# Per-token head attention on TensorE: 32-column weights in four column groups instead of 128-column block weights

## The chip, the cores and the metric

The kernel runs on one core of one Trainium2 chip. The metric is the device time of one execution in microseconds (us), read as the median of several runs.

## The reference

The input is x (8 batches, 256 tokens, 256 channels) and a context of the same shape. Two blocks follow each other. The first is an mLSTM cell with 8 heads (a decay matrix from gates, scores of query and key, a normaliser, then a norm), added to x. The second is a feed-forward block, in which the part that changes sits. Cut to what matters:

```
h  = rmsnorm(layernorm(x))
q  = (h @ Wq + bq).reshape(b, t, 16, 16)                      # 16 heads of 16 numbers for each token
kv = ((h @ Wdown + bdown) @ Wup + bup).reshape(b, t, 16, 32);  k, v = split(kv)
att = softmax(einsum('bthd,btgd->bthg', q, k) / 4)            # head against head, inside one token
out = einsum('bthg,btgd->bthd', att, v).reshape(b, t, 256)
x   = x + out @ Wo + bo
h2  = rmsnorm(x);  gate = softmax(h2 @ Wg + bg)
x   = x + sum over 8 experts e of gate[e] * (h2 @ We[e])
```

So the attention never crosses tokens: each token has its own 16x16 matrix of scores. A batch has 256 of them.

## The kernel before

**Split numbers.** Where the result has to keep float32's accuracy, an operand is cut into a high and a low part and a product is made of three matmuls: high*high, high*low, low*high (`split_mm`, L1159 to L1163). In the attention the parts are float16, elsewhere float32r.

**Attention, blocks of 8 tokens.** A batch's 256 tokens are 32 groups of 8 (`NG`, `T8`). q and kv are written to DRAM and read back (SP's piece `qkv`, L514 to L530) so that the partitions of `q_grp` and of `kv_grp` are 8 tokens x 16 channels, and `kv_grp` holds the keys and values of a group on the diagonal blocks of a 128x128 matrix, zeros elsewhere. `scores` (L1179, pieces `sc_a`, `sc_b`) makes the scores with the block keys as weights (128 columns) and q as the moving operand (16 columns): 32 groups x 3 parts = 96 weight loads and 96 matmuls, all into bank `w2`, partitions token x key head, 16 columns for each group. `weighted` (L1186, pieces `val_a`, `val_b`) does the same with the block values as weights and `prob_hi`, `prob_lo` as moving operands, into bank `w0`.

**Softmax, on the partition axis.** The sum and the maximum run over partitions here, so PE helps: ACT copies the scores (`sc_copy`, L846), PE transposes them (`scT`, L1343), DVE takes the maximum and spreads it over 16 columns (`max`, L1074 and L1075), PE subtracts it in PSUM with four float32 matmuls against a negative identity (`shift`, L1349), ACT takes exp twice (`probs`, L852 and L853), POOL makes the low part (`prob_lo`, L699). Two matmuls with `block_ones` sum the exponentials (`sums`, L1357 and L1358). The values are copied (`o_out`, L861) as are the sums (`sum_out`, L857), both go to DRAM and come back by token (SP's piece `o`, L503 to L513), and DVE divides (`o_norm`, L1080 and L1081). Then come `oT` (transposes, L1175), `wo`, `x2`, `h2T`, `gate` and the experts.

**Experts.** `X0` to `X7` (L1399 to L1412) are 48 matmuls of 512 columns a batch, and on DVE `E0` to `E7` (L1141) 16 scaled additions a batch. The kernel uses them as filler between the dependent steps.

**Order.** Each engine runs its pieces in an order written out by hand: `program` (L332) plays a head, then rounds; in round s a piece with lag n works on batch s - n. The lists `PE_ORDER`, `PE_HEAD` and those of ACT, DVE, POOL and SP (L21 to L58) are that order. In a round PE works on four batches at once: the cell of one, the projections and scores of a second, the values and output projection of a third, the experts of a fourth. Waits are semaphores; `fill` (L1153) makes PE wait until a PSUM bank's last reader is done.

The gate matmuls of the cell (piece `gates`, L1225 to L1230) are of use later: they write two halves of a bank, partitions 0 to 63 and 64 to 127, with weights of 64 columns.

Of the kernel before, what the change touches and what calls it, by code (L numbers as in the profile page):

```python
# [13 lines left out]
P = 128  # L14
# [10 lines left out]
PE_HEAD = [("gw", 0), ("ctxT", 0), ("xT", 0), ("ctxT", 1), ("gates", 0), ("xT", 1), ("rowT", 0), ("ctxT", 2),  # L25
# [3 lines left out]
PE_TAIL = []  # L29
ACT_ORDER = [("exp0", 0), ("o_out", 2), ("hT_hi", 1), ("sum_out", 2), ("lg_exp", 3), ("dt_hi", 1), ("q_hi", 1),  # L30
             ("kv_hi", 1), ("exp1", 0), ("oT_hi", 2), ("pv_out0", 0), ("h2", 2), ("pv_out1", 0), ("h2_hi", 2),
             ("sc_copy", 1), ("lg_t", 2), ("probs", 1)]
ACT_HEAD = [("gw", 0), ("ctx_out", 0), ("x_out", 0), ("gates_out", 0), ("ctx_out", 1), ("tanh", 0), ("row_exp", 0),
            ("row_wg", 0), ("row_out", 0), ("x_out", 1), ("ctx_out", 2), ("weights", 0), ("ctx_out", 3), ("exp0", 0),
            ("gates_out", 1), ("x_out", 2), ("exp1", 0), ("pv_out0", 0), ("gates_out", 2), ("pv_out1", 0),
            ("we_hi", 0), ("x_out", 3), ("gates_out", 3), ("exp0", 1), ("hT_hi", 0), ("dt_hi", 0), ("q_hi", 0),
            ("kv_hi", 0), ("row_exp", 1), ("exp1", 1), ("pv_out0", 1), ("row_wg", 1), ("row_out", 1), ("pv_out1", 1),
            ("we_hi", 1)]
ACT_TAIL = []
DVE_ORDER = [("x1", 1), ("lg_max", 3), ("norm", 1), ("hT_lo", 1), ("gate", 3), ("E0", 3), ("score0", 0), ("dt_lo", 1),  # L40
             ("mask", 0), ("E1", 3), ("q_lo", 1), ("kv_lo", 1), ("E2", 3), ("o_norm", 2), ("E3", 3), ("oT_lo", 2),
             ("E4", 3), ("score1", 0), ("x2", 2), ("E5", 3), ("E6", 3), ("base", 2), ("E7", 3), ("h2_lo", 2),
             ("cell", 0), ("max", 1)]
DVE_HEAD = [("start", 0), ("stat", 0), ("xn", 0), ("stat", 1), ("stat", 2), ("xn", 1), ("stat", 3), ("row_abs", 0),
            ("row_scan", 0), ("row_m", 0), ("bias", 0), ("xn", 2), ("score0", 0), ("mask", 0), ("score1", 0),
            ("xn", 3), ("cell", 0), ("x1", 0), ("norm", 0), ("hT_lo", 0), ("score0", 1), ("dt_lo", 0), ("mask", 1),
            ("q_lo", 0), ("row_abs", 1), ("kv_lo", 0), ("row_scan", 1), ("score1", 1), ("row_m", 1)]
DVE_TAIL = []
POOL_ORDER = [("rs_a", 2), ("prob_lo", 3), ("rs_b", 2), ("rms", 3), ("en", 1), ("off", 1), ("y", 2), ("keys", 0)]
POOL_HEAD = [("start", 0), ("consts", 0), ("rstd", 0), ("rstd", 1), ("row_a", 0), ("rstd", 2), ("keys", 0),  # L50
             ("rstd", 3), ("w_lo", 0), ("en", 0), ("off", 0), ("keys", 1), ("rs_a", 0), ("rs_b", 0), ("en", 1),
             ("row_a", 1), ("off", 1), ("y", 0), ("keys", 2), ("we_lo", 0), ("rs_a", 1), ("prob_lo", 0), ("rs_b", 1),
             ("rms", 0), ("en", 2), ("off", 2), ("y", 1), ("keys", 3), ("rs_a", 2), ("we_lo", 1)]
POOL_TAIL = []
SP_ORDER = [("out", 5), ("vals", 1), ("x", 1), ("o", 3), ("qkv", 2), ("rows", 1)]
SP_HEAD = [("start", 0), ("wo", 0), ("gates", 0), ("weights", 0), ("rows0", 0), ("we", 0), ("vals", 0), ("x", 0),
           ("rows", 0), ("vals", 1), ("x", 1), ("bias", 0), ("gates", 1)]
# [24 lines left out]
def build(nc, x, ctx_in, g_xattn, g_ffn, igate_w, igate_b, fgate_w, fgate_b, ln_scale,  # L82
# [27 lines left out]
    with ExitStack() as es:  # L110
# [13 lines left out]
        neg_ident = sb("neg_ident", [P, P])  # L124
# [3 lines left out]
        block_ones = sb("block_ones", [P, P], F16)  # L128
# [82 lines left out]
        sum_nat = sb("sum_nat", [P, NJ, H])  # L211
        rsum = sb("rsum", [P, NJ, H])
# [21 lines left out]
        def flat(ap, dt=F32):  # L234
# [4 lines left out]
        gw_kv = prob_hi[0:GP, :].bitcast(F32)  # L239
        ls_row = prob_lo[:, :].bitcast(F32)  # L240
        wq_raw = smax_x[:, :, :].rearrange("p a b -> p (a b)").rearrange("p (c n) -> p c n", c=NC)
# [4 lines left out]
        sc_sb, prob, o_grp = (part(k) for k in range(9, 12))  # L246
        sum_grp = part(12, T8)
# [19 lines left out]
        sum_dram = nc.dram_tensor("sum_dram", [S, H], F32, kind="Internal").ap()  # L267
# [9 lines left out]
        woload = sem("woload")  # L277
# [31 lines left out]
        cell_chain, x1_chain, max_chain, o_chain, x2_chain = (  # L309
            sem(n) for n in ("cell_chain", "x1_chain", "max_chain", "o_chain", "x2_chain"))  # L310
# [8 lines left out]
        sc_done, sc_copied, scT, max_ready = sem("sc_done"), sem("sc_copied"), sem("scT"), sem("max_ready")  # L319
        shifted, e_hi, e_lo = sem("shifted"), sem("e_hi"), sem("e_lo")  # L320
        sums, values, sum_ready, o_ready = sem("sums"), sem("values"), sem("sum_ready"), sem("o_ready")
        o_normed = sem("o_normed")
# [82 lines left out]
        def _(sp):  # L405
# [744 lines left out]
        def _(pe):  # L1150
# [42 lines left out]
            def run(piece, b):  # L1193
# [142 lines left out]
                if piece == "sc_b":  # L1336
                    scores(range(NG // 2, NG)).then_inc(sc_done, 1)
# [101 lines left out]
```

## Time and profile before

| what | value |
|---|---|
| median of three runs | 446.83 us (442.11, 446.83, 454.26) |
| the profiled execution, its own time | 446.62 us |
| its span in the trace | 444.9 us |
| mean granted TensorE clock in it | 0.835 of full |

The profiled execution ran for 1.7 us outside the span of its instructions. A matmul's duration in the trace is from issue to the end of its drain, so neighbouring matmuls overlap; what a run of them costs is the distance between their starts. [...]

### The profile page before, as it was taken

Reading aid. Unit: us, or ns where it says so; the run is one execution under the profiler, and the core shown is the slowest. Engines: PE = TensorE matmul, PEld = TensorE weight load, DVE = VectorE, ACT = ScalarE, POOL = GpSimd, SP = SyncE. Lnnn points to the kernel's source line nnn. Section 1 sums busy time; section 2 is a strip of 40 time slices with the busy share of each in tenths; the row PEclk is TensorE's granted clock in tenths of the full one; section 3 lists DMA queues with packets and bytes.
Section 4 is the critical chain, followed back from the end, with each engine's and each line's share of the span. In section 5 each row is a group of like instructions: output and inputs, shape, how many; then the busy total and the mean of one; then the engine's idle time right before and its main releaser. Section 6 shows DMA issues by size and latency. Waiting matters only on the chain.

```text
span 444.9 us, 8629 instructions
## 1 busy us (share of the span) xinstructions
PE 378.3 (85%) x3325; PEld 300.4 (68%) x3340; DVE 255.2 (57%) x597; ACT 125.7 (28%) x261; POOL 135.7 (31%) x210
## 2 busy tenths in 40 slices
PE   1427987775989899999999999999999989869776
PEld 1415665563868767876887788778768877567554
DVE  5448334547344855766674768467756746712655
ACT  1147232722231223224223304222232222212020
POOL 8508531247104810360073017203700630301000
PEclk9987756755575689998988999899989978956989
DMA  4922711390347043734850572338137403922000
GB/s 130 297 72 53 201 24 34 98 72 0 71 106 69 2 74 100 46 74 71 107 68 26 117 78 51 51 109 61 51 50 124 45 6 83 97 35 27 25 24 24
DMA packets 142488, 31.69 MB, mean 71 GB/s; under 512 B 124640, under 2 KB 140256, under 8 KB 142448
## 3 DMA queue, kind: packets, MB, share of 16 engines
q1 hardware_dynamic: 141952, 31.01, 40.5%
q8 instruction: 26, 0.43, 0.4%
q10 hardware_dynamic: 496, 0.13, 0.1%
q14 instruction: 14, 0.11, 0.1%
HBM read 20.18 MB, written 10.62 MB: 69 GB/s over the span
## 4 chain that ended last, share of the span: by engine, by line
PE 65%; DVE 10%; DMA 6%; POOL 6%; issue 5%; ACT 4%; SPq 3%; POOLq 0%; DVEq 0%; ACTq 0%
PE w L1161 7%; PE bank_x L1161 6%; PE bank_x L1162 6%; PE bank_x L1163 6%; PE bank_o L1324 5%; PE w L1163 5%; PE w L1162 5%; PE bank_m L1310 4%; PE w L1175 4%; DMA q_grp<-q_dram 3%; PE w L1349 3%; SPq L529 2%; PE w L1168 2%; PE w L1272 2%; PE w L1271 2%
## 5 line engine op out<-in xcount | busy, mean ns | idle before, releaser
L1141 DVE SCALAR_TENSOR_TENSOR work<-bank_x,gate,work 128x256 f32<-128x256 f32 x128 | 61.6, 482 | 31.0 <-PE bank_x L1163 27.3
L722 POOL TENSOR_TENSOR gpw<-gmv 128x2 f32<-128x2 f32 x8 | 2.0, 245 | 189.6 <-DVE gmv L903 189.6
L1161 PE MATMUL bank_x<-we_hi,h_hi 128*128 128x512 f32 x128 | 58.6, 458 | 1.3 <-issue 1.1
L1162 PE MATMUL bank_x<-we_lo,h_hi 128*128 128x512 f32 x128 | 53.5, 418 | 0.0
L1163 PE MATMUL bank_x<-we_hi,h_lo 128*128 128x512 f32 x128 | 53.2, 416 | 0.0
L1324 PEld LDWEIGHTS bank_o<-vals,cell 128*128 128x128 f32 x256 | 35.7, 218 | 3.0 <-DVE cell L1067 1.0
L1161 PEld LDWEIGHTS bank_x<-we_hi,h_hi 128*128 128x128 f32 x128 | 26.8, 209 | 14.0 <-issue 7.1
L1324 PE MATMUL bank_o<-vals,cell 128*128 128x33 f32 x256 | 35.0, 296 | 0.8 <-DVE cell L1067 0.8
L1161 PE MATMUL w<-q_grp,kv_all 128*128 128x16 f16 x256 | 26.3, 178 | 5.4 <-DMA q_grp<-q_dram 5.4
L1163 PEld LDWEIGHTS bank_x<-we_hi,h_lo 128*128 128x128 f32 x128 | 26.0, 203 | 6.2
L1161 PEld LDWEIGHTS w<-prob_hi,kv_all 128*128 128x128 f16 x256 | 25.7, 118 | 6.2 <-issue 6.2
L1161 PEld LDWEIGHTS w<-q_grp,kv_all 128*128 128x128 f16 x256 | 25.8, 118 | 5.8 <-DMA q_grp<-q_dram 5.8
L1162 PEld LDWEIGHTS bank_x<-we_lo,h_hi 128*128 128x128 f32 x128 | 26.4, 206 | 3.8
L1161 PE MATMUL w<-prob_hi,kv_all 128*128 128x16 f16 x256 | 26.2, 178 | 3.2 <-issue 3.2
L1162 PE MATMUL w<-q_grp,kv_all 128*128 128x16 f16 x256 | 26.2, 178 | 0.0
L1163 PE MATMUL w<-q_grp,kv_all 128*128 128x16 f16 x256 | 26.2, 178 | 0.0
L1163 PE MATMUL w<-prob_hi,kv_all 128*128 128x16 f16 x256 | 26.2, 178 | 0.0
L1162 PE MATMUL w<-prob_lo,kv_all 128*128 128x16 f16 x256 | 26.2, 178 | 0.0
L1175 PE MATMUL w<-ident,work 128*128 128x128 f32 x96 | 19.5, 338 | 7.8 <-DVE work L1023 3.7
L1162 PEld LDWEIGHTS w<-q_grp,kv_all 128*128 128x128 f16 x256 | 25.8, 118 | 0.1
L1163 PEld LDWEIGHTS w<-q_grp,kv_all 128*128 128x128 f16 x256 | 25.7, 118 | 0.0
L1163 PEld LDWEIGHTS w<-prob_hi,kv_all 128*128 128x128 f16 x256 | 25.7, 118 | 0.0
(255 smaller groups left out, 948.4 us busy)
## 6 DMA issues: line engine op xcount, KB each, us to landing
kv_dram<-kv_nat SPq DMA_DIRECT2D x8, 512.0 KB, 2.8
kv_all<-kv_dram SPq DMA_DIRECT2D x64, 64.0 KB, 4.2
vals<-in_ctx SPq DMA_DIRECT2D x16, 128.0 KB, 3.4
we_raw<-in_L_ffn_We SPq DMA_DIRECT2D x2, 1024.0 KB, 7.9
work<-in_x SPq DMA_DIRECT2D x8, 256.0 KB, 2.7
q_dram<-q_nat SPq DMA_DIRECT2D x8, 256.0 KB, 2.1
q_grp<-q_dram SPq DMA_DIRECT2D x8, 256.0 KB, 6.1
o_dram<-work SPq DMA_DIRECT2D x8, 256.0 KB
```

The lines of the kernel that those rows point to most:

```text
L529: sp.dma_start(kv_grp[t * H:(t + 1) * H, :, t, :], kv_src[t]).then_inc(grp_loaded, 16)
L1141: dve.scalar_tensor_tensor(out=acc[:, j, :], in0=bank_x[k % 2][:, u * D:(u + 1) * D], scalar=gate[:, j, ex:ex + 1], in1=(base if ex == 0 e ...
L1161: pe.matmul(dst, a_hi, b_hi, start=start, stop=False, skip_group_check=True)
L1162: pe.matmul(dst, a_hi, b_lo, start=False, stop=False, skip_group_check=True)
L1163: return pe.matmul(dst, a_lo, b_hi, start=False, stop=stop, skip_group_check=True)
L1168: return pe.matmul(dst, ones3[:, :], bias3[:, off:off + size], start=False, stop=True, skip_group_check=True)
L1175: ins = pe.transpose(bank[:, c * S + j * P:c * S + (j + 1) * P], src[:, j, c * P:(c + 1) * P], ident[:, :])
L1271: pe.matmul(bank[:, :], dt[:, tk], wu_hi[:, :], start=True, stop=False, skip_group_check=True)
L1272: pe.matmul(bank[:, :], dt[0:L, tk], wu_lo[:, :], start=False, stop=False, skip_group_check=True)
L1310: ins = pe.matmul(bank_pair[i][:, n * P:(n + 1) * P], ct_all[rows, c, cols], qt_all[rows, c, cols], start=(n == 0), stop=(n == NC * NJ - 1 ...
L1324: pe.matmul(bank_o[:, (2 * n + i) * VW:(2 * n + i + 1) * VW], cell[:, i, n * P:(n + 1) * P], vals_v[b % 2][:, j, c, 2 * p + i, :], start=T ...
L1349: ins = pe.matmul(w2[:, col * P:(col + 1) * P], smax_x[:, col * T8:(col + 1) * T8, :].rearrange("p t g -> p (t g)"), neg_ident[:, :], star ...
```

## The change

q (and later the exponentials) becomes the weights: 32 columns, 16 of the high and 16 of the low part, of one group of 8 tokens. The block keys (or values), 128 columns, are streamed. Four such products stand side by side in the array, each writing its own 32 partitions of the bank (the four column groups), of which the first 16 are used. A bank takes 16 groups of tokens, so a batch has two halves, a (bank `w2`) and b (bank `w0`), and each step of the softmax exists twice. The scores now have heads on partitions and keys on the free axis.

- PE: `scores` and `weighted` are replaced by `in_columns` (4 x 3 x 4 = 48 matmuls of 128 columns for a half, so 96 for the scores and 96 for the values of a batch as before). `scT`, `shift` and `sums` go; `pt_a` and `pt_b`, four float32 transposes each, turn the exponentials.
- DVE: `max` and `o_norm` go; `max_a/b` (maximum, then subtraction), `sum_a/b` (sum, reciprocal), `pt_lo_a/b` (low part), `o_a/b` (values times reciprocal sum) come.
- ACT: `sc_copy`, `probs`, `sum_out`, `o_out` go; `soft_a/b` (exp in place), `pt_hi_a/b` come. POOL: `prob_lo` goes.
- SP: the sums no longer travel; the output goes to DRAM with four transfers. The output's channel order is now that of the reference, so Wo is loaded by one plain transfer instead of 16.
- All order lists are new. The longest lags go from 3 to 5 for the experts, and the other lags shift likewise.

```diff
-PE_ORDER = [("arg0", 0), ("shift", 2), ("lgT", 3), ("state", 0), ("X0", 3), ("val_a", 2), ("val_b", 2), ("hT", 1),
-            ("sums", 2), ("X1", 3), ("qk0", 0), ("down", 1), ("q", 1), ("kv", 1), ("arg1", 0), ("X2", 3), ("pv0", 0),
-            ("X3", 3), ("qk1", 0), ("oT", 2), ("X4", 3), ("wo", 2), ("X5", 3), ("pv1", 0), ("X6", 3), ("X7", 3),
-            ("h2T", 2), ("sc_a", 1), ("sc_b", 1), ("gate", 2), ("scT", 1)]
+PE_ORDER = [("hT", 3), ("X1", 5), ("arg1", 2), ("down", 3), ("q", 3), ("kv", 3), ("pv0", 2), ("X2", 5), ("X3", 5),
+            ("oT", 4), ("X4", 5), ("qk1", 2), ("wo", 4), ("X5", 5), ("pv1", 2), ("X6", 5), ("arg0", 1), ("X7", 5),
+            ("h2T", 4), ("gate", 4), ("sc_a", 3), ("sc_b", 3), ("X0", 4), ("state", 1), ("pt_a", 3), ("qk0", 1),
+            ("pt_b", 3), ("val_a", 3), ("val_b", 3), ("lgT", 4)]
...
+DVE_ORDER = [("dt_lo", 3), ("E0", 5), ("E1", 5), ("q_lo", 3), ("kv_lo", 3), ("E2", 5), ("E3", 5), ("oT_lo", 4),
+             ("E4", 5), ("score1", 2), ("x2", 4), ("E5", 5), ("base", 4), ("E6", 5), ("cell", 2), ("h2_lo", 4),
+             ("x1", 2), ("max_a", 3), ("max_b", 3), ("sum_a", 3), ("E7", 5), ("pt_lo_a", 3), ("norm", 2),
+             ("pt_lo_b", 3), ("sum_b", 3), ("o_a", 3), ("o_b", 3), ("score0", 1), ("hT_lo", 2), ("lg_max", 4),
+             ("gate", 4), ("mask", 1)]
...
+        soft_bank = [w2, w0]
...
-                    sp.dma_start(o_dst, o_grp[:, :].rearrange("p (i c) -> p i c", c=H)).then_inc(o_stored, 16)
-                    sp.wait_ge(sum_ready, b + 1)
-                    sp.dma_start(sum_dst, sum_grp[:, :].rearrange("p (i c) -> p i c", c=H)).then_inc(o_stored, 16)
...
+                    for j in range(4):
+                        sp.dma_start(o_dst[j], o_grp[32 * j:32 * j + H, :, :]
+                                     .rearrange("h a (n d) -> h (a n) d", d=HD)).then_inc(o_stored, 16)
...
+                    act.activation(prob[:, a, :], prob[:, a, :], ACT.Exp, scale=HSCALE).then_inc(e_ready, 1)
...
+                    act.activation(pt_v(pt_hi, a), bank_v(soft_bank[a]), ACT.Copy).then_inc(pT_hi, 1)
...
+                    Chain(dve, sub_chain, 2 * b + a, 1).step(dve.tensor_reduce(smax[:, a, :], s_v, AX.X, ALU.max))
...
+                    dve.tensor_tensor(prob[:, a, :].rearrange("p (r g) -> p r g", g=H), s_v,
+                                      smax[:, a, :].unsqueeze(2).to_broadcast([P, 4 * T8, H]), ALU.subtract)\
+                       .then_inc(sub_ready, 1)
...
+                        dve.tensor_reduce(rsum[:, a, :], prob[:, a, :].rearrange("p (r g) -> p r g", g=H), AX.X, ALU.add))
+                    dve.reciprocal(rsum[:, a, :], rsum[:, a, :]).then_inc(sum_ready, 1)
...
+                    dve.tensor_tensor(pt_v(pt_lo, a), bank_v(soft_bank[a]), pt_v(pt_hi, a), ALU.subtract)\
+                       .then_inc(pT_lo, 1)
...
+                    dve.tensor_tensor(o_grp[:, a, :].rearrange("p (r d) -> p r d", d=HD),
+                                      soft_bank[a][:, :].rearrange("p (r d) -> p r d", d=HD),
+                                      rsum[:, a, :].unsqueeze(2).to_broadcast([P, 4 * T8, HD]), ALU.mult)\
+                       .then_inc(o_ready, 1)
...
+            def in_columns(bank, a, left, right):
...
+                for i in range(4):
+                    cols = slice(i * P, (i + 1) * P)
+                    for n, (x, y, m) in enumerate(zip(left, right, (32, 32, 16))):
+                        for j in range(4):
+                            ins = pe.matmul(bank[32 * j:32 * j + m, cols], x(4 * a + i, j, m), y[8 * j + 4 * a + i], start=(i == 0 and n == 0),
+                                            stop=(i == 3 and n == 2), skip_group_check=True)
...
+                    in_columns(soft_bank[a], a, (lambda i, j, m: q_grp[:, 8 * j + i, 0:m],) * 2
+                               + (lambda i, j, m: q_grp[:, 8 * j + i, H:H + m],), (k_hi, k_lo, k_hi))\
+                        .then_inc(sc_done, 1)
...
+                    for i in range(4):
+                        ins = pe.transpose(soft_bank[a][:, i * P:(i + 1) * P], prob[:, a, i * P:(i + 1) * P], ident[:, :])
+                    ins.then_inc(pT, 1)
...
+                    in_columns(soft_bank[a], a, (lambda i, j, m: pt_hi[:, 4 * i + j, 0:m],) * 2
+                               + (lambda i, j, m: pt_lo[:, 4 * i + j, 0:m],), (v_hi, v_lo, v_hi))\
+                        .then_inc(values, 1)
```

## Rows read from the trace of the kernel before

**Rows 1.** page, part 1: busy us (share of the span) xinstructions

```profile
PE 378.3 (85%) x3325; PEld 300.4 (68%) x3340; DVE 255.2 (57%) x597; ACT 125.7 (28%) x261; POOL 135.7 (31%) x210
```

**Rows 2.** stretches: a ramp round, a full round, the end

```profile
core 0: us, PE busy (x) PEld busy (x) DVE busy (x) ACT busy (x) POOL busy (x), PEclk, DMA share, GB/s
111.60:152.60 41.00, 37.74 (x347) 31.72 (x346) 19.55 (x36) 11.68 (x25) 14.26 (x19) 0.59 0.40 66
275.40:316.20 40.80, 39.77 (x398) 31.87 (x400) 26.68 (x66) 12.14 (x26) 11.70 (x20) 0.96 0.45 67
398.00:445.00 47.00, 38.06 (x232) 28.70 (x232) 22.55 (x56) 5.40 (x12) 2.49 (x5) 0.85 0.11 23
```

**Rows 3.** timeline of PE in a full round: start us, us, instructions

```profile
275.49 1.16 PE L1349 MATMUL w<-neg_ident,smax_x 128*128 128x128 f32 x8 [0.21 <-DVE smax_x L1075]
...
282.29 1.10 PE L1175 MATMUL w<-ident,work 128*128 128x128 f32 x4
283.32 0.60 PE L1357 MATMUL w<-prob_hi,block_ones 128*8 128x512 f16 x1
...
284.28 0.80 PE L1161 MATMUL bank_x<-we_hi,h_hi 128*128 128x512 f32 x1
...
299.53 0.27 PE L1310 MATMUL bank_m<-qt_all,ct_all 32*128 32x128 f32 x1
...
299.65 0.27 PE L1310 MATMUL bank_s<-qt_all,ct_all 32*128 32x128 f32 x1
299.85 0.66 PE L1175 MATMUL w<-ident,work 128*128 128x128 f32 x4
```

**Rows 4.** short stretches of PE: 96 small matmuls, what follows, two column groups

```profile
279.10:282.28 3.18, 3.17 (x96) 0.97 0.30 88
96.40:99.60 3.20, 3.19 (x96) 0.50 0.39 63
282.30:285.50 3.20, 3.20 (x14) 0.50 0.36 38
22.77:23.64 0.87, 0.87 (x10) 1.00 0.21 61
51.43:53.19 1.76, 1.76 (x10) 0.50 0.54 155
```

**Rows 5.** groups of PEld: xcount, busy us, mean ns of one

```profile
L1161 PEld LDWEIGHTS w<-prob_hi,kv_all 128*128 128x128 f16 x256 | 25.7, 118 | 6.2 <-issue 6.2
```

**Rows 6.** groups of DVE: xcount, busy us, mean ns

```profile
L1075 DVE COPY smax_x<-smax 128x512 f32<-128x512 f32 x8 | 7.5, 943 | 0.3
L1030 DVE SCALAR_TENSOR_TENSOR ht_lo<-w,g_col,ht_hi 128x256 fp32r<-128x256 f32 x16 | 7.0, 479 | 20.0 <-ACT ht_hi L811 20.0
...
L1074 DVE TENSOR_REDUCE smax<-w 128x32 f32<-128x512 f32 x8 | 5.5, 692 | 10.0 <-PE w L1343 10.0
L1081 DVE TENSOR_TENSOR work<-work,rsum 128x512 f32<-128x512 f32 x8 | 5.5, 691 | 0.3
...
L1080 DVE RECIPROCAL rsum<-sum_nat 128x32 f32<-128x32 f32 x8 | 2.7, 343 | 1.3 <-DMA sum_nat<-sum_dram 1.3
```

**Rows 7.** groups of ACT, the last of the attention

```profile
L861 ACT ACTIVATE work<-w 128x512 f32<-128x512 f32 x8 | 4.8, 597 | 33.3 <-PE w L1163 33.3
```

**Rows 8.** chain that ended last, in the last batch: start us, us, what

```profile
391.42 0.20 PE w L1161
...
407.69 4.00 DMA sum_dram<-work
...
412.11 2.59 DMA sum_nat<-sum_dram
...
415.10 0.70 DVE work L1081
...
415.85 0.66 PE w L1175 x4
```

**Rows 9.** the same chain, in the first batch

```profile
102.34 4.42 DVE smax_x L1075
```

More of the change, by code:

```diff
@@ L39 @@
-ACT_TAIL = []
[L40 to L47, printed above, removed]
@@ L54 @@
 POOL_TAIL = []
-SP_ORDER = [("out", 5), ("vals", 1), ("x", 1), ("o", 3), ("qkv", 2), ("rows", 1)]
-SP_HEAD = [("start", 0), ("wo", 0), ("gates", 0), ("weights", 0), ("rows0", 0), ("we", 0), ("vals", 0), ("x", 0),
-           ("rows", 0), ("vals", 1), ("x", 1), ("bias", 0), ("gates", 1)]
+SP_ORDER = [("rows", 1), ("qkv", 2), ("vals", 0), ("out", 4), ("x", 0), ("o", 2)]
+SP_HEAD = [("start", 0), ("gates", 0), ("weights", 0), ("rows0", 0), ("we", 0), ("gates", 1), ("vals", 0), ("x", 0),
+           ("rows", 0), ("vals", 1), ("bias", 0)]
@@ L245, in build @@
             part(k).rearrange("p (j d) -> p j d", j=NJ) for k in range(9))
-        sc_sb, prob, o_grp = (part(k) for k in range(9, 12))
-        sum_grp = part(12, T8)
+        prob, o_grp = (work[:, k * NJ * D:(k + 2) * NJ * D].rearrange("p (a n) -> p a n", a=2) for k in (9, 11))
         o_nat = part(13).rearrange("p (j d) -> p j d", j=NJ)
@@ L318, in build @@
         kv_done, kv_hi, kv_lo = sem("kv_done"), sem("kv_hi"), sem("kv_lo")
[L319 to L322, printed above, removed]
+        sc_done, sub_chain, sub_ready, e_ready = sem("sc_done"), sem("sub_chain"), sem("sub_ready"), sem("e_ready")
+        pT, pT_hi, pT_lo, values = sem("pT"), sem("pT_hi"), sem("pT_lo"), sem("values")
+        sum_chain, sum_ready, o_ready, pt_zeroed = sem("sum_chain"), sem("sum_ready"), sem("o_ready"), sem("pt_zeroed")
         oT, oT_hi, oT_lo = sem("oT"), sem("oT_hi"), sem("oT_lo")
@@ L474, in run @@
                     load_weights()
-                if piece == "wo":
-                    rows = P // H
-                    for c in range(NC):
-                        for r in range(rows):
-                            sp.dma_start(wo_raw[r * H:(r + 1) * H, c, :],
-                                         Wo.rearrange("(h d) n -> d h n", d=HD)[c * rows + r]).then_inc(woload, 16)
                 if piece == "bias":
@@ L526, in run @@
                     sp.wait_ge(qkv_stored, 32 * (b + 1))
-                    wait(sp, values, b)
+                    wait(sp, values, 2 * b)
                     for t in range(T8):
@@ L563, in more_consts @@
             def more_consts():
[L565 removed]
+                for buf, v in ((ident_bf, 0.0), (ones3, 1.0), (a_rows, 1.0)):
                     made(pool.memset(buf[:, :], v))
@@ L1331, in run @@
                     ins.then_inc(pv_done, 1)
-                if piece == "sc_a":
+                if piece in ("sc_a", "sc_b"):
+                    a = "ab".index(piece[-1])
                     pe.wait_ge(grp_loaded, 16 * NKV * (b + 1))
-                    fill(w2, e_hi, b + 1)
-                    scores(range(NG // 2))
-                if piece == "sc_b":
-                    scores(range(NG // 2, NG)).then_inc(sc_done, 1)
-                if piece == "scT":
-                    pe.wait_ge(sc_copied, b + 1)
-                    fill(w0, max_ready, b + 1)
-                    for col in range(4):
-                        ins = pe.transpose(w0[:, col * P:(col + 1) * P], sc_sb[:, col * P:(col + 1) * P], ident[:, :])
-                    ins.then_inc(scT, 1)
```

193 lines of the change are left out of this document (79 added, 114 removed), and 3 rows, old and new, of the table PE_HEAD.

## The prediction

> **What bounds the kernel now.** I read the page first, then the table of stretches, then the timeline of PE in one full round, then single stretches of it, and last the chain of waits at both ends. The page gives PE 378.3 of 444.9 us and DVE 255.2 [rows 1]. The mean hides two regimes. In a full round (275.40 to 316.20) PE is busy 39.77 of 40.8 us at a granted clock of 0.96, DVE 26.68, ACT and POOL 12 each: PE is the bound, with 1.0 us idle [rows 2]. In the ramp (111.60 to 152.60) and at the end (398 to 445) PE waits for single steps; the ramp is granted only 0.59 [rows 2]. So an edit counts by what it takes off PE in a full round, and by its latency at the ends.
>
> Two facts decide the rest. First, the attention is cheap on PE: 96 weight loads with their 16-column matmuls take 3.18 us, 33.1 ns a pair, and a load's own record of 118 ns only overlaps its neighbours [rows 4, 5]. At the lower clock (0.50) 96 pairs still take 3.20 us [rows 4]: the pair is not bound by the array's clock. A batch has 192 pairs, 6.4 us of a 40.8 us round. Second, column groups do work side by side: in the gate matmuls, two groups of 64 columns, four pairs of records take 0.87 us at full clock and 1.76 us at half [rows 4]. [...]
>
> **The change part by part**, against the profiled execution (446.62 us, span 444.9; the median of the runs shown, 446.83, is the same).
>
> *Pairs.* 192 pairs a batch stay 192. [...] I take 30 ns: near the 33 ns that a pair of instructions costs now whatever the clock, with a little off for the 32-column weights. That is 192 x 3 = 0.6 us off a round. The gain on which the edit seems to rest is small, since what it shrinks was already overlapped.
>
> [...] No row here has a 32-column float16 load.
>
> *Softmax on PE.* Gone are `shift`, 1.16 us in its row with the last drain lying under the next work, so 1.0; `scT`, four float32 transposes, 1.03 us at half clock (282.29 to 283.32 for the same four instructions), so 0.5; `sums`, 0.96 us from 283.32 to 284.28 at half clock, 0.5 at full [rows 3]. Added are eight transposes, 1.0. Net 1.0 us off a round.
>
> *Clock.* Behind the 3.2 us of 16-column matmuls the granted clock is 0.50 from 282.30 to 285.50, and the work there (transposes, sums, X0) takes twice its time: 1.6 us lost a round [rows 4]. The new matmuls stream eight times the columns in the same time, so the fall may not come. Bounds 0 and 1.6; I take 0.8, since new gaps may bring a fall elsewhere.
>
> *Changes of array shape.* From the 32-row matmuls of `qk` to the full array the starts are 0.20 us apart, where the pairs of `qk` follow each other at 0.11 (299.53, 299.65 being neighbours) [rows 3]: 0.1 us a change. The scores and the values each enter and leave a shape of their own: 0.4 us more a round. Bounds 0 and 0.8.
>
> *DVE.* Gone: maximum 0.69, spreading 0.94, reciprocal 0.34, division 0.69, together 2.66 us. Added for two halves, by the nearest rows: maximum, subtraction, sum and output multiplication at 0.69 each, reciprocal 0.34, low part of 256 elements 0.48: 2 x 3.58 = 7.2 us [rows 6]. DVE goes from 26.7 to 31.2 us a round. It hides under PE as long as the round is longer and no step is late. The late one would be `pt_lo_a`, for which `val_a` waits on PE with `val_b` and `lgT` behind it: from the end of `sc_a` DVE has two maxima and subtractions (2.8), `sum_a` (1.0), `E7` (1.0), then `pt_lo_a` (0.5), 5.3 us; PE meanwhile has `sc_b`, X0, `state`, `pt_a`, `qk0`, `pt_b`, about 1.6+1.4+0.5+0.5+0.9+0.5 = 5.4 us. That is even, so I add 0.3 us of waiting a round (bounds 0 and 2). ACT loses about five instructions of 0.60 us and gets two of them and two of half the size [rows 7]; POOL loses its low part. Neither binds; costed at nothing, under PE's round.
>
> *DMA and SP.* The sums' way out and back goes; the output is four issues instead of one plus the sums' one, about 1 us more on SP, hidden in a full round. The 16 loads of Wo at the start become one; they lay ahead of a wait for the gates, so the start gains 1 us at most, though the new head orders may move it by 2 to 4 us either way.
>
> *Round.* 40.8 - 0.6 - 1.0 - 0.8 + 0.4 + 0.3 = 39.1 us, 1.7 off. The first scores start at 96.40 [rows 4], the last at 391.42 [rows 8]: seven intervals, 11.9 us.
>
> *Ends.* In the last batch, from the first score to the transposes of the output takes 24.4 us (391.42 to 415.85): scores, copy, transposes, maximum, shift, exp, values, sums, then 4.00 us for the sums' store, 2.59 for their load, about 1 for the division [rows 8]. New, by the same durations: `sc_a`+`sc_b` 3.0, second maximum and subtraction 1.5, exp 0.6, transposes 0.5, high 0.4, low 0.5, `val_b` 1.5, output 0.7, four issues 2, landing 2, load 2.6, some 1 for semaphores: 16.3 us. Of the 8 us, experts X0 to X3 stand on PE between and eat some: I take 5. In the first batch the spreading of the maximum took 4.42 us beside POOL's work [rows 9], against 0.5 to 0.9 elsewhere; it goes, and so does the hop over POOL. I take 4 us for the ramp and 1 for the head.
>
> *Sum.* 11.9 + 5 + 4 + 1 = 21.9; 446.6 - 21.9 = 424.7, so **425 us**, a 4.9% gain of which 10 us do not come from PE's throughput.
>
> **The rivals.**
>
> *A. The groups do not overlap with each other's weight loads (slower).* Each group's load must wait for streams in flight, so a pair costs far more than now. [...] Price: there are 192 x 8 = 1536 pairs, each ns above 30 costs 1.5 us. The break-even is 30 + 21.9/1.536 = 44 ns; over 2% slower from 50 ns. At 60 ns, 46 us more: 471 us.
>
> *B. DVE and the chain through it become the bound.* PE's savings turn into waits, the round stays at 40.8, only the ends gain: 446.6 - 10 = 437 us. For it: DVE at 31.2 of 39.1 us with four more dependent steps in a round, and a fuller DVE holds back E0 to E7 and so the expert banks. Against: DVE was idle 14 us a round [rows 2].
>
> *C. Four groups stream together with nothing in the way.* 13 to 20 ns a pair and the full clock: round 40.8 - 2.6 - 1.0 - 1.6 + 0.4 = 36.0, DVE at 31.2 then adding about 1: 37. 7 x 3.8 + 10 = 37 off, 410 us.
>
> **How the numbers follow.** My forecast 0.50, A 0.15, B 0.20, C 0.15. About 2% (9 us) is what a measurement of this kernel can tell from no change, so faster means under 438, slower over 456. Faster: forecast 0.44, B 0.07, C 0.15, together 0.66. Same: forecast 0.06, B 0.13, A 0.02, together 0.21. Slower: A 0.13. The range of 8 in 10 runs from 404 (most of C) to 450 (all of B, the mild part of A); the forecast's own is 414 to 438.
>
> **What would show it.** Right: a half's 48 `in_columns` matmuls take 1.3 to 1.6 us; no lower clock right behind the values; a full round near 39 us with PE still over 90% busy and DVE near 31; the chain between the last scores and output transposes near 17 us. Wrong: 48 matmuls over 2.1 us (A); PE idle over 3 us a round before `val_a`, before the low part's readers or at the experts (B); under 1.0 us for 48 (C). The ends are wrong if the first scores start later than 100 us.

## The result, and the profile after

The changed kernel takes 438.83 us (median of 20 runs, 433.97 to 446.05), the kernel before 446.43 beside it: ratio 0.983, interval 0.980 to 0.986. Forecast was 425. Some executions are slower, at a lower mean clock: ratios and intervals here use the fast executions alone, medians use all of them, so the two need not match. The profiled execution took 433.97 us (span 432.2, clock 0.876), the fastest of its runs, while that of before lies at its median; so the two profiles differ by 12.7 us and the medians by 7.6. Its page, part 1, answering to [rows 1]:

```profile
PE 348.4 (81%) x3278; PEld 273.4 (63%) x3292; DVE 296.5 (69%) x663; ACT 120.1 (28%) x253; POOL 124.3 (29%) x197
```

PE is busy 30 us less and DVE 41 us more (the forecast's 4.5 us a batch made 36). The span fell by less than half of what PE lost. Stretches of the kernel after, in the order first interval between scores, a full round, two stretches of it, the end; they answer to [rows 2, 4]:

```profile
core 0: us, PE busy (x) PEld busy (x) DVE busy (x) ACT busy (x) POOL busy (x), PEclk, DMA share, GB/s
101.31:143.43 42.12, 30.16 (x342) 23.86 (x344) 29.52 (x52) 10.61 (x23) 20.47 (x22) 0.78 0.49 66
225.30:266.30 41.00, 38.83 (x397) 31.21 (x402) 31.86 (x73) 11.55 (x25) 10.55 (x18) 0.92 0.51 72
225.90:229.40 3.50, 3.50 (x87) 3.08 (x76) 3.25 (x9) 0.63 (x1) 1.44 (x3) 0.51 0.00 0
246.40:249.80 3.40, 3.40 (x11) 2.73 (x10) 0.18 (x1) 0.56 (x2) 0.00 (x0) 0.50 0.47 172
381.45:432.20 50.75, 36.98 (x327) 28.92 (x326) 28.67 (x67) 5.67 (x13) 1.68 (x4) 0.92 0.12 27
```

The full round is 41.0 us, where 40.8 stood before: no gain at all. PE is busy 38.83 of it, 0.9 less than before, and idle 2.2 instead of 1.0. The granted clock is 0.92, not 0.96: there are two stretches at 0.50, not one. The timeline of PE in that round shows the new wait and the second stretch (start, duration, instruction, and in brackets the idle time before it):

```profile
222.06 0.60 PE L1167 MATMUL w<-ident,work 128*128 128x128 f32 x4
224.50 0.30 PE L1153 MATMUL w<-h_hi,wg_hi 128*32 128x256 f32 x1 [1.84 <-DVE h_lo L1101]
...
225.31 2.98 PE L1178 MATMUL w<-kv_all,q_grp 128*32 128x128 f16 x96
228.22 0.79 PE L1153 MATMUL bank_x<-we_hi,h_hi 128*128 128x512 f32 x1
...
244.30 1.97 PE L1313 MATMUL bank_o<-vals,cell 128*128 128x33 f32 x16
246.10 0.81 PE L1316 MATMUL bank_o<-state,qt_all 128*128 128x66 f32 x4
246.67 0.77 PE L1153 MATMUL bank_x<-we_hi,h_hi 128*128 128x512 f32 x1
247.24 0.63 PE L1154 MATMUL bank_x<-we_lo,h_hi 128*128 128x512 f32 x1
247.67 0.63 PE L1155 MATMUL bank_x<-we_hi,h_lo 128*128 128x512 f32 x1
```

Three things are to be seen. The 96 small matmuls of the scores run from 225.31 to X0 at 228.22, mostly at half clock (mean 0.62), and still cost what they cost at full clock: the row's 2.98 us are 2.98 again at 347.76, where the clock is 1.00. `gate` stands on PE for 1.84 us because DVE's `h2_lo` is late. And `pv0` (16 matmuls of 33 columns) ends in a fall of the clock that lies on X2, whose matmuls then follow each other at 0.43 us instead of 0.23: seven of them, 1.5 us lost. X0, caught by the end of the first fall, loses 0.5. Where the time between the two profiles went, by the first scores of each batch (before: first 96.41, then 45.25, 45.62, 40.87, 41.38, 40.75, 40.83, 40.32; after: first 101.31, then 42.12, 40.94, 40.93, 40.96, 41.00, 40.50, 33.69):

| stretch, us | forecast | measured |
|---|---|---|
| start to the first scores | -1 | +4.9 |
| seven intervals with the ramp | -15.9 | -14.9 |
| of these, the four full rounds in the middle | -6.8 | -0.4 |
| of these, the first two and the last | -9.1 | -14.4 |
| last scores to the end | -5 | -2.7 |
| sum | -21.9 | -12.7 |

### The profile page after: what moved, and what is told of

Read it like the earlier page. It is cut to its first block, busy times and chain, and to the rows that moved or that the text cites. A ratio compares the mean times of both kernels' runs of the same rounds, so it can differ in the third digit from the quotient of the medians.

```text
span 432.2 us, 8589 instructions
## 1 busy us (share of the span) xinstructions
PE 348.4 (81%) x3278; PEld 273.4 (63%) x3292; DVE 296.5 (69%) x663; ACT 120.1 (28%) x253; POOL 124.3 (29%) x197
## 4 chain that ended last, share of the span: by engine, by line
PE 63%; DVE 18%; issue 5%; DMA 4%; ACT 3%; SPq 3%; POOL 3%; POOLq 0%; DVEq 0%; ACTq 0%
PE w L1178 9%; PE bank_x L1153 7%; PE bank_o L1313 6%; PE bank_x L1154 6%; PE bank_x L1155 6%; PE w L1153 4%; PE bank_m L1299 4%; PE w L1155 3%; PE w L1154 3%; PE w L1167 2%; PE w L1160 2%; DVE fbs L874 2%; PE bank_o L1316 2%; PE w L1335 2%; DMA x_all<-in_x 2%
## 5 line engine op out<-in xcount | busy, mean ns | idle before, releaser
L1313 PEld LDWEIGHTS bank_o<-vals,cell 128*128 128x128 f32 x256 | 31.9, 200 | 4.1 <-issue 2.0
L1178 PE MATMUL w<-kv_all,q_grp 128*32 128x128 f16 (+1 forms) x768 | 23.8, 295 | 3.4 <-DMA q_grp<-q_dram 3.4
L1178 PE MATMUL w<-kv_all,pt_hi 128*32 128x128 f16 x512 | 23.1, 295 | 2.2 <-DVE pt_lo L1065 2.2
L1178 PEld LDWEIGHTS w<-kv_all,q_grp 128*32 128x32 f16 (+1 forms) x768 | 21.5, 115 | 5.2 <-DMA q_grp<-q_dram 3.8
L1044 DVE SCALAR_TENSOR_TENSOR cell<-bank_m,decay 128x512 f32<-128x512 f32 x16 | 11.0, 687 | 16.4 <-PE bank_s L1299 15.9
L1299 PE MATMUL bank_m<-qt_all,ct_all 32*128 32x128 f32 x128 | 21.2, 312 | 1.2 <-ACT decay L816 1.2
L1299 PE MATMUL bank_s<-qt_all,ct_all 32*128 32x128 f32 x128 | 21.2, 312 | 0.0
L1299 PEld LDWEIGHTS bank_m<-qt_all,ct_all 32*128 32x128 f32 x128 | 17.8, 212 | 5.0 <-issue 3.4
L1178 PE MATMUL w<-kv_all,pt_lo 128*16 128x128 f16 x256 | 20.4, 296 | 0.0
L1167 PEld LDWEIGHTS w<-ident,work 128*128 128x128 f32 x96 | 12.2, 150 | 11.8 <-ACT work L846 4.3
L830 ACT ACTIVATE work<-work 128x512 f32<-128x512 f32 x16 | 10.1, 631 | 32.7 <-DVE work L1053 32.7
```

What stands on the lines that cost most here:

```text
L830: act.activation(prob[:, a, :], prob[:, a, :], ACT.Exp, scale=HSCALE).then_inc(e_ready, 1)
L1044: dve.scalar_tensor_tensor(out=cell[:, i, :], in0=bank_pair[i][:, :], scalar=QSCALE, in1=decay[:, i, :], op0=ALU.mult, op1=ALU.mult)\
L1167: ins = pe.transpose(bank[:, c * S + j * P:c * S + (j + 1) * P], src[:, j, c * P:(c + 1) * P], ident[:, :])
L1178: ins = pe.matmul(bank[32 * j:32 * j + m, cols], x(4 * a + i, j, m), y[8 * j + 4 * a + i], start=(i == 0 and n == 0), stop=(i == 3 and n = ...
L1299: ins = pe.matmul(bank_pair[i][:, n * P:(n + 1) * P], ct_all[rows, c, cols], qt_all[rows, c, cols], start=(n == 0), stop=(n == NC * NJ - 1 ...
L1313: pe.matmul(bank_o[:, (2 * n + i) * VW:(2 * n + i + 1) * VW], cell[:, i, n * P:(n + 1) * P], vals_v[b % 2][:, j, c, 2 * p + i, :], start=T ...
```

## The experiments

All are compared with the kernel before. The changed kernel stands at 0.983 (0.980 to 0.986). "Rounds" are the middle intervals between first scores in the profiled run, and "falls" the stretches at 0.50 in them, 3.4 us each where no length is given. Of an order list only the fragment that changes is shown.

**The changed kernel again (`c_control`).**

> The changed kernel itself, as the yardstick of the three kernels run beside it. Expected: 0.98 of the kernel before, 433 to 440 us, full rounds of 41.0 us from scores to scores, 28.3 ns from matmul to matmul in the attention.

436.89 us, 0.980 (0.976 to 0.985). Two of its rounds are 40.9 with two falls, and one is 39.25 without any. So a round without falls had nearly the forecast's length (39.1), but by luck, as its sum below shows; falls are not the same from run to run.

**The gate behind `sc_a` (`e1`).**

```diff
-("h2T", 4), ("gate", 4), ("sc_a", 3), ("sc_b", 3)
+("h2T", 4), ("sc_a", 3), ("gate", 4), ("sc_b", 3)
```

> PE's piece gate of each round moves behind sc_a. Theory W (the round is long because PE stands 1.84 us before gate, waiting for the low part of h2): sc_a covers the wait, each full round falls from 41.0 to about 39.2 us, six of them give 11 us, 428 us. Theory L (the granted clock takes it back: the round has been 40.9 us in both kernels although PE's work in it fell, and the clock falls took 1.6 us in the one and about 2.4 in the other): the wait goes, but the lower clock lasts longer or catches wider matmuls, and the round stays within 0.5 us of 41.0. Theory D (DVE is the bound): the wait moves to another place on PE, with DVE over 33 us busy of 41, round unchanged, clock unchanged.

437.72 us, 0.982 (0.977 to 0.986): no change. The view of waits for PE in 225 to 267 us (us in total, times, longest):

```profile
PE w L1178 <- DVE pt_lo L1065: 0.9, 2, 0.6
PE bank_s L1288 <- issue: 0.5, 3, 0.2
PE w L1335 <- ACT work L830: 0.4, 1, 0.4
PE w L1153 <- DVE h_lo L1101: 0.3, 1, 0.3
```

The wait for `h_lo` went from 1.84 to 0.3, and 1.3 us came up at the next readers of DVE's chain, so the wait is not that of one piece. Three full rounds stayed at 40.8 to 40.9 and the last took 39.75, with PE idle for 1.8 to 2.0 us of each. They have one fall each, that on X2: the harmless one on the scores is gone, and nothing was won by it.

**Less work for PE (`e3`)** (the product of h2's low part with We's high part is left out in X0 to X3, 8 matmuls of 512 columns, 1.85 us a batch).

```diff
-                        ins = split_mm(bank_x[k % 2][:, :], h2_hi[...], h2_lo[...], we_hi[...], we_lo[...], ...)
+                        if k < 4: two matmuls, h2_hi*we_hi and h2_hi*we_lo
```

> Leaves out the product of low h2 and high We in X0 to X3: 8 matmuls of 512 columns less in every batch, 8 x 0.23 = 1.85 us of PE's time. If PE's throughput sets the round: 39.1 us a round, in all 8 x 1.85 = 15 us less (424). If the round is held at 41 us by the clock: the time at 0.50 grows in the full rounds and the gain there is under 0.5 us a round, 4 us in all. If DVE holds it: no more time at the lower clock, PE idle 1.8 us more a round, DVE idle unchanged at about 9 us.

433.62 us, 0.971 (0.965 to 0.977): 1.2% of the 3.4% (8 x 1.85 = 14.8 us) that was taken off PE. A round without falls is 38.39, one with a single fall 39.91, one with a fall of 6.8 us is 41.56: here the rounds did move, by what they had of falls. Without falls the round is 0.9 shorter than the control's; the rest of the 1.85 went into PE's waiting, idle for 3.1 us.

**Less work for DVE (`e4`)** (the maximum's reduction is left out, 2 x 0.68 us a batch; the scores are copied instead).

```diff
-                    Chain(dve, sub_chain, 2 * b + a, 1).step(dve.tensor_reduce(smax[:, a, :], s_v, AX.X, ALU.max))
...
-                    dve.tensor_tensor(prob..., s_v, smax..., ALU.subtract)
+                    dve.tensor_scalar(prob..., s_v, 0.0, None, ALU.add)
```

> Leaves out the maximum in the softmax: max_a and max_b keep one pass over the bank (a copy with 0.0 added) and lose the reduction, 2 x 0.68 us of DVE in every batch, in the stage from cell to o_b in which DVE was busy without a gap (219.8 to 243). Theory D (that stage is DVE's, which is why moving gate won nothing): a full round falls by 1.0 to 1.4 us, 8 to 10 us in all, 428. Theory P (PE's throughput and the clock alone set the round): nothing is won but the chain at the ends, under 3 us in all.

438.64 us, 0.989 (0.984 to 0.994): no gain. Rounds 40.8 with two falls, 38.86 in the one without, 0.4 less than the control's. PE still waits 1.9 us for `h_lo`, which DVE makes ahead of the maximum. Taking 1.4 us off the engine that PE waits for changed nothing as long as the falls recurred.

**X2 ahead of `pv0` (`e6`).** No fewer instructions; only what stands behind the 33-column matmuls changes.

```diff
-("kv", 3), ("pv0", 2), ("X2", 5), ("X3", 5)
+("kv", 3), ("X2", 5), ("pv0", 2), ("X3", 5)
```

> PE's X2 goes ahead of pv0, between the key/value projection and the 33-column matmuls. In the trace the granted clock is 0.50 from 246.4 to 249.8, behind pv0, on X2 and X3, and costs 1.7 us there; the one round of the control without any stretch at 0.50 took 39.25 us against 40.9. Theory C (what PE did just before decides the fall): the fall goes or moves to narrow matmuls, the full round becomes 39.3, 10 us in all. Rival: the fall stays with the place in the round or moves to other wide work, no change.

437.07 us in the median with a wide spread (427.93 to 445.32), ratio 0.971 (0.961 to 0.980). A full round of its profile:

```profile
227.92:267.16 39.24, 36.87 (x395) 29.46 (x396) 31.78 (x73) 11.56 (x25) 10.57 (x18) 1.00 0.46 76
```

Three full rounds of 39.24 to 39.29 in a row and one of 38.86, the clock at 1.00 throughout. In this execution both falls are away, the harmless one on the scores too, and 1.7 us a round with them. DVE's work is the same 31.8. It isn't so in every execution: three took 428 to 432 us at a mean clock of 0.885 to 0.891, the other three 442 to 445 us at 0.854 to 0.864, and no profile shows these.

**Both moves, with the other suspects.** `e9` is the gate's move and X2's; `e10` adds `norm` behind `pt_lo_b` and the bias piece early; `e11` is `e9` with the maximum left out.

> Both moves: gate behind sc_a (alone it won nothing, 40.9 us a round with one fall each) and X2 ahead of pv0 (39.25 us a round without falls). If the falls hid the gain of the first move, a round without falls is now 39.25 less the wait that goes, of 1.8 us on gate some 0.9 came back on pt_a and the values: 38.3 us, 423 to 428 us in all. If DVE's stage sets the round, it stays at 39.2.

> All four moves of order together (gate behind sc_a, X2 ahead of pv0, norm behind pt_lo_b, bias ahead of score0), the version meant to beat both kernels: 0.5 us a round less than with two moves and first scores 2 us earlier, 420 to 425 us. Rival: falls come back somewhere and the round is 40.9 again, 437.

> The two moves and the maximum's reduction left out, as in the kernel without it (1.36 us of DVE less in every batch). There the round stayed at 40.8 with falls and was 38.86 in its one round without any, against 39.25. If DVE's stage sets the round once PE has no wait of its own on gate, this kernel's round is 1.0 to 1.3 us shorter than with the two moves alone (37.0 to 37.3). If PE sets it, under 0.4 us.

`e9`: 430.99 us, 0.965 (0.961 to 0.968). `e10`: 430.42 us, 0.961 (0.956 to 0.965). `e11`: 425.36 us, 0.946 (0.939 to 0.951). One full round of `e9` and of `e11`:

```profile
222.86:261.76 38.90, 37.61 (x395) 29.44 (x396) 31.24 (x71) 11.16 (x25) 10.54 (x18) 1.00 0.48 76
```

```profile
224.27:261.60 37.33, 37.13 (x395) 29.48 (x396) 29.26 (x69) 11.31 (x26) 10.61 (x18) 1.00 0.49 80
```

`e9` and `e10` beat both kernels; they can't be told from each other by their times, and both missed the times expected of them, while `e11`'s rounds came near the 37.0 to 37.3 expected. The gate's move won nothing without falls either: `e9`'s rounds are 39.64, 38.90 and 39.25, as `e6`'s were. `e10`'s rounds without falls are shorter, 38.34 and 38.56; then comes one of 42.37 with three falls' length (10.2 us) in it, as its rival said, and takes the gain back.

```profile
226.71:265.05 38.34, 37.42 (x394) 29.52 (x394) 30.19 (x71) 11.07 (x25) 10.50 (x18) 1.00 0.45 76
```

In `e11` DVE has 2 us less in its round and PE's idle time falls from 1.3 to 0.2. The edit, worth nothing under the falls (`e4`), is worth 1.6 to 1.8 us a round here (37.33 and 37.48 against 38.90 and 39.25). Not all of that is the maximum's 1.4: DVE's normalisation (L1000), which takes 1.7 us in `e9` beside POOL's addition of bo (L700, from 231.93), takes 0.8 in `e11`, where that addition starts at 233.36, behind it. And without falls, but with `gate` in its old place, the same edit gave 0.4 in the one round there is (`e4`). So DVE's stage holds up the rounds that have no falls, and the falls hid that; how the gain divides between the maximum, the normalisation and the gate's place is not shown.

**`norm` (`e5`) or the bias piece (`e2`) alone.**

```diff
-("pt_lo_a", 3), ("norm", 2), ("pt_lo_b", 3), ("sum_b", 3)
+("pt_lo_a", 3), ("sum_b", 3), ("pt_lo_b", 3), ("norm", 2)
...
-("xn", 3), ("score0", 0), ("mask", 0), ("score1", 0), ("bias", 0), ("row_abs", 1)
+("xn", 3), ("bias", 0), ("score0", 0), ("mask", 0), ("score1", 0), ("row_abs", 1)
```

> DVE's order in the softmax becomes pt_lo_a, sum_b, pt_lo_b, norm. Today norm runs at 232.08 beside POOL's addition of bo (232.08 to 233.55) and takes 1.62 us where it took 0.82 in the kernel before. Theory D: norm falls to 0.8 us, val_b starts 0.8 us earlier, 0.5 to 0.8 us a round, 4 to 6 us in all. Theory P: norm falls to 0.8 but the round stays.

> DVE's piece bias (bias split and the clearing of half of kv_all and of the transposed exponentials, 6.8 us from 58.06 to 64.88) moves from between score1 and cell of the first batch to before score0, where DVE is idle for 8 us from 41.3. Theory: it stood in front of cell of batch 0, whose input POOL had ready at 63.2, so the first scores start about 2 us earlier than 101.3, and 4 to 5 us earlier if the POOL result itself comes earlier; total 2 to 4 us less. Rival: the first scores wait for the projections on PE, which other head pieces delay, and nothing changes (under 1 us).

`norm` later: 440.80 us, 0.985 (0.976 to 0.995), no difference seen. `norm`'s last step does fall to 0.81 us, and the rounds stay at 40.6 to 40.9 with two falls; in `e10` the same move goes with rounds 0.6 us shorter than `e9`'s. Bias early: 436.42 us, 0.981 (0.976 to 0.986); the first scores start at 99.96, 1.4 us sooner than in the kernel after. That may be chance: with the head unchanged they start anywhere from 100.9 to 105.8 in eleven profiles of the changed kernel and its variants, and in `e10`, bias early too, at 104.16.

**The head (`e15`).** Moved are the bias piece as above, `row_abs` of batch 1 behind `norm`, and `row_scan` behind `hT_lo`; `e16` adds the moves of `e9`.

```diff
-            ("bias", 0), ("row_abs", 1), ("cell", 0), ("x1", 0), ("row_scan", 1), ("norm", 0), ("score0", 1),
-            ("hT_lo", 0), ("row_m", 1)]
+            ("cell", 0), ("x1", 0), ("norm", 0), ("row_abs", 1), ("score0", 1),
+            ("hT_lo", 0), ("row_scan", 1), ("row_m", 1)]
```

> The changed kernel with three pieces of VectorE's head moved: bias (with its three memsets, 4.4 us) to the idle stretch at 41 us, row_abs of batch 1 behind norm, row_scan (2.9 us) behind hT_lo. If these pieces on VectorE's chain make the first scores late (101.3 to 102.7 us against 96.4 before), the first scores start at 94 to 97 us. If the whole then follows them, the time falls by 4 to 7 us, to a ratio of 0.967 to 0.974. If the next rounds are set by something else (batches 1 to 3 reach their scores no sooner), the first interval grows by what the first scores gain and the ratio stays at 0.979 to 0.985, as with the bias piece alone.

> The same head with the gate behind sc_a and X2 ahead of pv0, the pair that gave 430.99 us (0.9645). Head theory: 3 to 6 us less, 425 to 428 us, ratio 0.951 to 0.958. Rival (the ramp takes it back): 430 to 432 us. If the falls of the clock come back with the shifted start, full rounds are above 40 us and the ratio is 0.97 or more.

Both missed, the other way. `e15`: 445.33 us, 1.005 (1.001 to 1.008); first scores at 108.36. `e16`: 451.25 us, 0.999 (0.994 to 1.004); first scores at 109.24. In `e16`, with X2 ahead of `pv0` as in `e9`, the falls are back: its full rounds are 40.85, 40.87, 44.07 and 42.94 us with 3.4, 3.4, 10.2 and 10.2 us at 0.50. The fall from 213.4 to 216.8 lies on X2 itself, behind the projections' matmuls of 256 and 512 columns and ahead of the 33-column ones. So a fall can come with no narrow matmul in the 5 us before it, and this order alone does not keep falls away. DVE's timeline in `e15`:

```profile
71.65 0.74 DVE L1000 TENSOR_SCALAR work<-work,fmv,frs 128x256 f32<-128x256 f32 x2 [2.01 <-POOL frs L682]
72.42 0.42 DVE L920 SCALAR_TENSOR_TENSOR work<-work 48x256 f32<-48x256 f32 x1
79.59 0.69 DVE L1044 SCALAR_TENSOR_TENSOR cell<-bank_m,decay 128x512 f32<-128x512 f32 x1 [6.75 <-PE bank_s L1299]
```

`norm` ends at 72.4, 3.6 us sooner than in the kernel after. But behind `row_abs` (L920) ACT's `row_exp` and `exp0` are queued, for them PE's `qk0` of batch 1, and behind that on PE the `hT` of batch 0: DVE stands 6.75 us. I had followed DVE's queue and neither ACT's nor PE's. The run still tells what the head is worth: the first scores came 7.0 us later than in the kernel after, the four middle rounds are the same (40.54 to 41.00, there 40.50 to 41.00), and the span is 10.7 us longer. A late head is not taken back later.

**What a small matmul costs.** First the inner loops swapped (`e7`: three products of one column group in a row, then the next group; it asks whether the 28.3 ns rest on the groups taking turns), then (`e12`) streams of 64 columns in place of 128 (half of the keys and channels left out).

```diff
-                    for n, (x, y, m) in enumerate(zip(left, right, (32, 32, 16))):
-                        for j in range(4):
+                    for j in range(4):
+                        for n, (x, y, m) in enumerate(zip(left, right, (32, 32, 16))):
```

```diff
-                    cols = slice(i * P, (i + 1) * P)
+                    cols = slice(i * P, i * P + P // 2)
...
-                            ins = pe.matmul(..., x(4 * a + i, j, m), y[8 * j + 4 * a + i], ...)
+                            ins = pe.matmul(..., x(4 * a + i, j, m), y[8 * j + 4 * a + i][:, 0:P // 2], ...)
```

> in_columns runs its two inner loops the other way round, so that the three matmuls of one column group follow each other instead of the four groups taking turns. [...]

> The changed kernel with every stream of the attention cut from 128 to 64 columns: the scores and values of the other half of the keys and channels are left out. Four matmuls of four column groups now start every 113 ns, at either clock. If that time is a load's or an issue's, the 48 matmuls of a half still take 1.33 to 1.37 us (28 ns each) and nothing moves. If it is the streams' (four groups by some shared path), they take 0.7 to 0.9 us (15 to 18 ns) and a round loses up to 2 us of PE's work, of which little shows while the falls of the clock recur.

Swapped: 438.57 us, 0.987 (0.980 to 0.994), and still 28.3 ns a matmul. In the records four matmuls start some 10 ns apart, and the next four on average 113 ns after them, as before the swap. The records do not name the column group, but their weights have 32, 32 and 16 columns, four of a kind each time, where the program has 32, 32, 16 for one group before the next. So matmuls of other groups overtake those that the program issues first. Its rounds alternate: 39.3 us without a fall, 42.5 to 42.7 with one of 6.8 us and more. Half the columns: 435.54 us, 0.965 (0.955 to 0.975). PE's timeline at the scores:

```profile
225.10 1.62 PE L1178 MATMUL w<-kv_all,q_grp 128*32 128x64 f16 x96
```

From the first start to the last 96 matmuls take 1.38 us, where 128 columns take 2.69: 14.5 against 28.3 ns each. The time is the stream's, not a load's or an issue's. Its rounds are 40.5 to 40.8 with one or two falls all the same, although PE has 2.6 us less work; the one without is 38.47.

**What a round before costs without its fall.** In the kernel before, X1 (`e8`, shown), X0 (`e13`) or `sums` (`e14`) is put between `val_a` and `val_b`.

```diff
-("X0", 3), ("val_a", 2), ("val_b", 2), ("hT", 1), ("sums", 2), ("X1", 3)
+("X0", 3), ("val_a", 2), ("X1", 3), ("val_b", 2), ("hT", 1), ("sums", 2)
```

> The kernel before with one piece moved on PE: X1 stands between val_a and val_b instead of behind sums. It asks what the old round costs when the granted clock doesn't fall in it. Theory C (a fall follows the narrow matmuls and sends every round to 40.9 us): the fall behind the values goes, the round becomes 39.2 to 39.5 us, 439 us. If the fall only moves to another place the round stays at 40.9.

> The kernel before with X0 moved from ahead of val_a to between val_a and val_b, so that no run of 192 small matmuls stands together. It asks what a full round of the kernel before costs without the fall of the clock. If the fall goes, rounds come to about 39.2 (40.8 less the 1.6 us that the stretch 282.30 to 285.50 loses), and then the change's shorter work for PE is worth little more than the clock. If the fall stays or grows, as it did with X1 moved, rounds stay at 40.8 or go above it, and what its round costs without falls stays open.

> The kernel before with sums (16 float16 matmuls of 8 columns and its transposes' copy) moved between val_a and val_b. Same question as the run with X0 moved, with less work moved. Fall gone: rounds near 39.2 us. Fall kept behind the values: rounds 40.8, total within 0.5% of the kernel before.

X1: 468.33 us, 1.038 (1.031 to 1.045). X0: 462.32 us, 1.034 (1.026 to 1.042). `sums`: 445.97 us, 1.004 (0.998 to 1.010). None removed the fall. With X1 there a round has

```profile
236.40:284.22 47.82, 46.37 (x402) 37.24 (x401) 26.38 (x65) 11.92 (x26) 11.44 (x20) 0.82 0.39 63
```

48 us at a clock of 0.82, 17 us of it at half clock. The fall moved and grew. This profile is of the slowest of its six executions (478.11 us); the others took 460 us and more. X0's rounds are 43.2 to 45.7 us, those of `sums` 40.3 to 41.3. What the kernel before does in a full round without falls was never seen; by its rows it would be 40.8 - 1.6 = 39.2, an estimate.

## Why the prediction was wrong

*What bounds the kernel, pairs, softmax on PE, DVE's work: right.* 192 pairs cost 28.3 ns each at either clock (forecast 30). The little taken off the 33 ns for 32-column weights was a guess, and their load records hardly differ: 113 to 118 ns, where those of 128 columns took 118. That column groups work side by side, the timeline of the gate matmuls of before shows: the two of a pair start 3 to 7 ns apart, the next pair 0.21 to 0.22 us later at full clock, 0.42 to 0.48 at half. PE's busy time in a round without falls is 36.87 (`e6`); before it was 39.77 with 1.6 of a fall in it, so 38.2: 1.3 less, where the terms -0.6, -1.0 and +0.4 made 1.2. DVE has 31.9 us a round, forecast 31.2. But my reason for the 30 ns was wrong: I took it for the cost of a pair of instructions, and half the columns take half the time (`e12`), so the nearness of 28.3 to 30 is luck. Rival C fell too: four groups together do not reach 20 ns, and the 13 that stand beside it no run shows; measured were 28.3, and 14.5 with half the columns.

*"Round: 40.8 ... = 39.1": the step that failed in the full rounds, in its clock and wait terms.* The clock term was to give back 0.8 of 1.6. The stretch behind the values did go, as forecast, but its place was taken by two others, and PE lost 2.0 us to them (38.83 busy with them, 36.87 without): nothing given back, 0.4 more lost. That eight times the columns might keep the fall away was a guess; a fall lies on the new matmuls themselves (0.51 in 225.90 to 229.40). "New gaps may bring a fall elsewhere" was priced as half a chance and was the whole case. The control's round and `e6` show the price, 1.7 us a round at the same work. The wait term was +0.3; PE's idle time rose by 1.1, from 1.0 to 2.2. The late step was `h2_lo`, not `pt_lo_a`, since `cell`, `norm` and the softmax share one unbroken stretch of DVE's queue. It was within the bounds 0 to 2. `e1` shows that the wait comes back elsewhere, `e11` that a shorter DVE stage shortens a round that has no falls. With the measured sizes the sum closes: 40.8 - 1.3 (PE's work) + 0.4 (falls) + 1.1 (idle) = 41.0. Where a round had no falls, 1.6 came back in place of 0.8 and the idle time was 2.4, 1.3 more than before in place of 0.3: the two errors cancel, and 39.25 lies near 39.1 for that reason.

*Rival B came nearest* (round stays at 40.8, 437 us, chance 0.20), and by its reason: of PE's 1.3 us less, 1.1 went into waits with falls, and all of it without (39.25 against an estimated 39.2 for the kernel before). Its sign, PE idle over 3 us, was not reached, and the wait stood at `gate`, which it did not name.

*"Ramp 4, head 1": the head failed.* The first two intervals and the last gained 14.4 us (forecast 9.1), which made up for the full rounds in part and was more than foreseen. Of the last one's 6.6, tried by no run, the rows show that its granted clock was 0.87 before and 1.00 after, and PE's busy time in it 34.67 and 28.75. The head, taken as 1 us earlier with "2 to 4 us either way", came 4.9 later: kv's part for the first scores left DVE at 82.6 before and at 87.5 after. This pair flatters it: over all profiles with either head the first scores start at 92.6 to 96.4 with the old one (four) and at 100.9 to 105.8 with the new (eleven), 8 us apart on average. Why is open. I suspected the bias piece with 4.4 us of memsets (of which the old head had 3.5, at 39.4 us) and `row_scan`. But with the bias piece early (`e2`) DVE stands 5.5 us before `row_abs` for a DMA, and `norm` begins at 64.50 instead of 65.33; and without `row_scan` in the way (`e15`) other queues bound. `e15` shows that a late head counts in full.

*"Ends 5": too high.* It measured 2.7. The chain that ended last, in the last batch, answers to [rows 8]:

```profile
388.16 3.05 PE w L1178 x82
391.23 0.70 DVE work L1073
392.02 0.32 SPq L505
392.38 0.56 SPq L505
392.99 1.20 SPq L505
394.23 4.39 DMA o_dram<-work
398.64 2.66 DMA work<-o_dram
401.34 1.12 PE w L1167 x4
```

Scores to output transposes take 19.9 us (381.45 to 401.34), forecast 16.3, before 24.4. I had priced the landing of the output at 2 us; it took 4.39, although the row of the sums' store, 4.00, was at hand [rows 8]. Four issues took 2.2, as priced. Behind it PE ran 6.9 us at half clock.

*The median* is 4.9 us above this profile. The control's profile (436.83 us) shows two things in which executions of one kernel differ: it reaches the second batch's scores at 147.09 instead of 143.43, and of its rounds one has a 6.8 us fall (42.1 us) and one none (39.25). No profile of an execution at 438.8 shows what makes the rest.

The falls come back in every full round of the kernel after, two of them 20.5 us apart. The harmless one starts 1.4 us behind the wait at `gate`, but the one that costs most does not stand behind idle time. Ahead of it, at 246.4, the kernel after has

```profile
240.00:246.30 6.30, 6.30 (x38) 4.36 (x37) 4.84 (x10) 3.53 (x6) 0.00 (x0) 1.00 0.42 69
```

In these 6.3 us PE had no gap, and its last work was 20 matmuls of 33 and 66 columns. What starts the falls stays open. Rival A (a group's load waits for the streams in flight, and a pair costs 44 ns or more) is not what the runs show: in the kernel after the records of a 32-column load take 113 to 118 ns and a pair 28.3, and in `e12`, where the loads are the same and only the streams are halved, a pair takes 14.5.

## What to carry to other kernels

Before counting what an edit takes off the busiest engine, ask what a round costs at the full clock and where in the round it falls: with recurring falls, rounds here stayed at 40.5 to 41.0 whether 1.4 us were taken off DVE or 2.6 off PE. Look at the clock after every change of order. One moved filler piece (X2 ahead of the narrow matmuls) went with rounds 1.7 us shorter in its profile, but only half of its executions had such times; with a later head the falls came back in the same order (`e16`), and a move of the same kind in the kernel before (X1 between the values) cost 4%. Profile more than one execution before a difference of a few us is put down to an edit: with one and the same head the first scores started up to 4.9 us apart. When pieces are moved in a hand-written order, follow the wait through every engine's queue: in `e15` a 0.42 us instruction (`row_abs`), moved together with two other pieces, held up ACT, PE and then DVE, and the first scores came 7 us later.

## What was not expected of the hardware

Four column groups with new 32-column weights at every matmul stream 4 x 128 columns in 113 ns and 4 x 64 in 58, at the granted clock of 1.00 and of 0.50 alike (the scores take 2.69 us in `e6` at 1.00 and in the kernel after mostly at 0.50): 1.10 to 1.13 columns per ns and group in both cases, near the 1.20 of a 512-column matmul of X2 at 0.50 (0.43 us from start to start); at 1.00 those take 0.23 us, 2.2 columns per ns. So such work loses nothing in a fall, and gains nothing from the full clock: the fall on the scores in 225.9 to 229.4 costs only what X0 loses behind it, 0.5 us.
